# Expert chunks of 6, 6, 6, 6, 5 and 3 groups in place of 6, 6, 6, 6, 6 and 2, with the last group's dispatch placed among expert blocks

### What does this kernel compute?

```python
# x (128, 128, 256), adj (128, 128, 128); W1 (256, 1024), W2 (1024, 256); 8 experts, w1 and w2 (8, 256, 256)
def gnn(x, adj, eps, W1, b1, rms_w, W2, b2):
    agg = eps * x + einsum('bnm,bmd->bnd', adj, x)
    h = einsum('bnd,dh->bnh', agg, W1) + b1
    h = silu(rmsnorm(h, rms_w))
    return einsum('bnh,hd->bnd', h, W2) + b2

def moe(tokens, router_w, w1, b1, w2, b2):          # 16384 tokens, the 2 best of 8 experts
    probs = softmax(tokens @ router_w.T)
    rw, re = top_k(probs, 2)
    rw = rw / max(rw.sum(-1), 1e-12)
    combine = zeros.at[token, re].set(rw)
    out = tokens
    for e in range(8):
        out = out + combine[:, e:e+1] * (gelu(tokens @ w1[e] + b1[e]) @ w2[e] + b2[e])
    return out

x = x + gnn(layernorm(x), adj, ...)
x = x + moe(layernorm(x), ...)
```

### Which lines change?

The last two chunks have five and three groups in place of six and two; `Plan` gives the last chunk's scatters to iteration 32, the first one without graph work, whose blocks now come before and around the last group's norm, logits, routing and placement. In iteration 32 these steps stand at fixed block numbers (`TOKENS_AT` and those beside it). A third `ys` buffer is added. The combines of the tail are handed out by a new rule: none behind the tail's first block, one behind each of the next 8 blocks, none up to block 20, and from there two behind every third block and one behind the others. The work of the blocks is the same, 170 in all.

```diff
@@ -17,13 +17,17 @@
 MASKED = -3.0e38
-CHUNK_GROUPS = (6, 6, 6, 6, 6, 2)
+CHUNK_GROUPS = (6, 6, 6, 6, 5, 3)
 BS = 256
 SCATTER_GROUPS = 3
 TAIL_BLOCKS = 8
 GATHER_LAG = 6
 RES_AHEAD = 4
 FREE = 2
+TAIL_EARLY = 8
+TAIL_AGAIN = 20
+TOKENS_AT, LOGITS_AT, ROUTE_AT, COUNT_AT, PLACE_AT, STAGE_AT = 1, 3, 3, 6, 7, 4
 class Plan:
@@ -51,6 +55,11 @@
             last = g0 + ng - 1
             self.route[last + 1] = c
             it = max(last + 2, free)
+            if last == NG - 1:
+                self.scatter[NG] = list(range(g0, g0 + ng))
+                self.avail.append(NG + 2)
+                continue
             for k in range(0, ng, SCATTER_GROUPS):
                 self.scatter[it] = list(range(g0 + k, min(g0 + k + SCATTER_GROUPS, g0 + ng)))
                 it += 1
@@ -84,7 +93,7 @@
         self.store_after, self.store_end = {}, {}
         last_of = [n0 + nb - 1 for _, _, n0, nb in self.chunks]
         g = 0
-        for it in range(NG + 1):
+        for it in range(NG):
             if g == NG or self.it_of[last_of[self.chunk_of_group[g]]] >= it:
                 continue
             u = list(range(GB * g, GB * g + GB))
@@ -98,9 +107,10 @@
             self.store_end[it] = [g]
             g += 1
         u = GB * g
-        for n in [m for m in range(self.blocks) if self.it_of[m] > NG]:
-            rate = 2 if n > last_of[-2] else 1
+        tail = self.run[NG][0]
+        for n in range(tail, self.blocks):
+            rate = 1 + (n % 3 == 0) if n >= tail + TAIL_AGAIN else int(0 < n - tail <= TAIL_EARLY)
             for _ in range(rate):
                 if u < GB * NG and n >= last_of[self.chunk_of_group[u // GB]] + GATHER_LAG:
                     self.after.setdefault(n, []).append(u)
@@ -229,7 +239,7 @@
     EXPERT_MAX = -(-NTM * P // BS)
     xs_dram = [nc.dram_tensor(f"xs{i}", [ROWS_MAX, D], F32, kind="Internal").ap() for i in range(2)]
-    ys_dram = [nc.dram_tensor(f"ys{i}", [ROWS_MAX, D], F32, kind="Internal").ap() for i in range(2)]
+    ys_dram = [nc.dram_tensor(f"ys{i}", [ROWS_MAX, D], F32, kind="Internal").ap() for i in range(3)]
     x2_dram = nc.dram_tensor("x2d", [NG, P, GB * D], F32, kind="Internal").ap()
     xn2_dram = nc.dram_tensor("xn2d", [NG, P, GB * D], F32, kind="Internal").ap()
     w1_dram = nc.dram_tensor("w1d", [NE, P, 2 * KC * D], F32, kind="Internal").ap()
             c = plan.chunk_of[n]
             k = plan.row_of(n) - plan.chunks[c][2]
-            return dram[c % 2][k * BS:(k + 1) * BS, :].rearrange("(p t) d -> p t d", p=P)
+            return dram[c % len(dram)][k * BS:(k + 1) * BS, :].rearrange("(p t) d -> p t d", p=P)
         def burst(it):
@@ -471,9 +481,9 @@
             def store_block(n):
                 c = plan.chunk_of[n]
-                if c >= 2 and n == plan.chunks[c][2]:
-                    g_end = plan.chunks[c - 2][0] + plan.chunks[c - 2][1]
+                if c >= 3 and n == plan.chunks[c][2]:
+                    g_end = plan.chunks[c - 3][0] + plan.chunks[c - 3][1]
                     sp.wait_ge(S["sum"], g_end * GB)
                 sp.wait_ge(S["yb"], n + 1)
                 sp.dma_start(block_rows(ys_dram, n), yb[:, n % 2, :, :]).then_inc(S[f"ys{n % 2}"], 16)
...
                     sp.wait_ge(S["xn2"], GB * (q + 1))
                     sp.dma_start(xn2_dram[q], xn2[:, :, :].rearrange("p b d -> p (b d)")).then_inc(S["norm_out"], 16)
                     sp.wait_ge(S["res"], GB * (q + 1))
                     sp.dma_start(x2_dram[q], x2[:, :, :].rearrange("p b d -> p (b d)")).then_inc(S["res_out"], 16)
+                def stage_rows(g):
+                    if g >= 3:
+                        sp.wait_ge(S[f"sc{g % 3}"], 128 * (g // 3))
+                    if g == 0:
+                        for s in range(2):
+                            sp.wait_ge(S[f"ew_out{s}"], 16 * NE)
+                    sp.wait_ge(S["norm_out"], 16 * (g + 1))
+                    sp.dma_start(xst[:, g % 3, :, :], xn2_dram[g].rearrange("p (b d) -> p b d", b=GB)).then_inc(S[f"stg{g % 3}"], 16)
+                if 0 <= q < NG - 1:
+                    store_sums()
                 for g in plan.at(plan.res_first, it):
                     load_res(g)
...
+                if it < NG:
+                    for g in plan.at(plan.scatter, it):
+                        stage_rows(g)
                 for n in plan.at(plan.run, it)[:1]:
                     know(plan.first_weights_after(n))
                 for n in plan.turned_first(it):
                     after_turn(n)
-                for n in plan.at(plan.run, it):
+                for k, n in enumerate(plan.at(plan.run, it)):
+                    if it == NG and k == LOGITS_AT:
+                        store_sums()
+                    if it == NG and k == STAGE_AT:
+                        for g in plan.scatter[NG]:
+                            stage_rows(g)
                     m = plan.first_weights_after(n)
                     if m is not None:
                         load_first(m)
@@ -663,18 +685,23 @@
                     if u >= 4:
                         pool.wait_ge(S["sum"], u - 3)
                     for k in range(2):
-                        pool.indirect_dma_start(yg[:, u % 4, k, :], None, ys_dram[c % 2],
+                        pool.indirect_dma_start(yg[:, u % 4, k, :], None, ys_dram[c % 3],
                                                 bass.IndirectOffsetOnAxis(ap=slot[:, c % 3, (g - g0) * GB + b, k:k + 1], axis=0)).then_inc(S[f"yg{u % 4}"], 16)
             def body(it):
                 q, n = it - 1, it + 1
                 if 0 <= q < NG and not burst(q):
                     power_of_sums(q)
-                for g, ts in scatter_halves(q)[4 if burst(q) else 0:]:
+                for g, ts in (scatter_halves(q)[4 if burst(q) else 0:] if q < NG else []):
                     scatter(g, ts)
+                halves = scatter_halves(it)
                 for g in plan.at(plan.combine, it):
                     gather(g)
-                halves = scatter_halves(it)
+                if it == NG:
+                    for g, ts in halves:
+                        scatter(g, ts)
+                if it >= NG:
+                    return
                 if burst(it):
                     for g, ts in halves[:2]:
...
+                if prv and gnn:
                     norm_sums()
                 if gnn:
                     silu(2)
                     high(2)
-                if prv:
+                if prv and gnn:
                     copy_xT(0)
                 if gnn:
                     silu(3)
...
@@ -860,11 +892,18 @@
                         turn_high(t)
                     if k == 3 and nxt and burst(it):
                         copy_rms(n)
-                c = plan.route.get(it)
-                if c is not None:
-                    nt = plan.chunks[c][1] * GB
-                    act.wait_ge(S["ra"], RA * c + RA_GAP)
-                    act.activation(half_tanh[:, 0:nt], gap[:, 0:nt], ACT.Tanh, scale=0.5).then_inc(S["tanh"], 1)
+                    if it == NG:
+                        if k == 0:
+                            norm_sums()
+                        if k == TOKENS_AT:
+                            copy_xT(0)
+                        if k == TOKENS_AT + 1:
+                            copy_xT(1)
+                            residual()
+                        if k == COUNT_AT:
+                            weigh(plan.route[NG])
+                if it < NG and plan.route.get(it) is not None:
+                    weigh(plan.route[it])
             body_first = -1
             split_W(0)
@@ -1097,6 +1136,10 @@
                 routed = plan.route.get(it)
                 placed = plan.route.get(it - 1)
                 late_n = plan.late_out(it)
+                if it >= NG:
+                    routed = None
+                if it > NG:
+                    placed = None
                 def scaled(j):
                     dve.wait_ge(S["hid"], J(g, j))
...
@@ -1157,11 +1200,14 @@
                 if placed is not None:
                     place_slots(placed, 3)
                     place_slots(placed, 4)
-                if prv:
+                def take_logits():
                     c = plan.chunk_of_group[q]
                     t0 = (q - plan.chunks[c][0]) * GB
                     dve.wait_ge(S["logit"], q + 1)
                     dve.tensor_copy(lg[:, t0:t0 + GB, :], X[1][:, 0:GB * NE].rearrange("p (t e) -> p t e", t=GB)).then_inc(S["lg"], 1)
+                if prv and gnn:
+                    take_logits()
                 if gnn:
                     scaled(6)
                 if placed is not None:
@@ -1219,6 +1265,17 @@
                         add_residual(it)
                     if k == 1 and gnn and burst(it):
                         sum_stats(it)
+                    if it == NG:
+                        last = plan.route[NG]
+                        if k == 0:
+                            shift_sums(q)
+                        if k == LOGITS_AT:
```

(28 more changed lines are left out.)

### What did one profiled run look like?

The page is one execution under the profiler, slowest core; times in us unless marked ns, Lnnn a source line. Parts: engine busy times, 40 slices in busy tenths (PEclk is TensorE's granted clock), DMA queues, the critical chain, the costliest instruction groups (busy, mean ns, idle before and its releaser), DMA issues. The chain is left out here.

```text
span 1859.1 us, 33700 instructions
## 1 busy us (share of the span) xinstructions
PE 1663.8 (89%) x11691; PEld 1534.8 (83%) x11691; DVE 1171.7 (63%) x2599; ACT 1100.6 (59%) x1935; POOL 629.7 (34%) x625
## 2 busy tenths in 40 slices
PE   5999998989999999999999999999999997688871
PEld 4788777878999998999988899988899996578771
DVE  3656656645577656667766676786566675365563
ACT  2576566546767666676666766666667664344440
POOL 0100110461000655021476222246512237474265
PEclk8999999989999999999999999999999998798985
DMA  6264522343445656545675655554745468699895
GB/s 212 82 224 148 193 97 95 137 152 123 153 134 170 213 180 221 171 139 174 226 246 203 200 167 168 190 203 184 247 150 173 148 222 285 229 314 310 304 372 177
DMA packets 189960, 359.69 MB, mean 193 GB/s; under 512 B 20528, under 2 KB 98272, under 8 KB 189664
## 3 DMA queue, kind: packets, MB, share of 16 engines
q1 hardware_dynamic: 164976, 290.37, 46.0%
q0 software_dynamic: 24576, 67.14, 10.6%
q10 hardware_dynamic: 240, 0.03, 0.0%
HBM read 344.88 MB, written 154.14 MB: 268 GB/s over the span
## 5 line engine op out<-in xcount | busy, mean ns | idle before, releaser
L1271 PE MATMUL O<-W_hi,act_hi 128*128 128x256 f32 x1024 | 303.3, 296 | 19.7 <-DVE act_lo L1113 19.7
L652 POOL DMA_INDIRECT xs<-late,slot x256 | 262.0, 1023 | 168.9 <-DMA late<-xn2d 94.0
L686 POOL TENSOR_TENSOR rrms<-ms,neg_half 128x4 f32<-128x4 f32 x32 | 36.5, 1141 | 820.1 <-DVE ms L1079 820.1
L666 POOL DMA_INDIRECT late<-ys,slot x256 | 255.6, 998 | 162.3 <-issue 89.0
L1273 PE MATMUL O<-W_hi,act_lo 128*128 128x256 f32 x1024 | 288.3, 282 | 0.0
L1272 PE MATMUL O<-W_lo,act_hi 128*128 128x256 f32 x1024 | 288.2, 281 | 0.0
L1113 DVE TENSOR_TENSOR act_lo<-y,act_hi 128x512 fp32r<-128x512 f32 x256 | 176.5, 689 | 147.9 <-ACT act_hi L755 147.9
L852 ACT ACTIVATE gelu<-F,b_of 128x256 f32<-128x256 f32 x340 | 142.9, 471 | 199.4 <-PE F L1273 163.8
L749 ACT ACTIVATE y<-y,cols 128x512 f32<-128x512 f32 x256 | 182.9, 715 | 91.3 <-DVE y L1108 91.3
L1108 DVE SCALAR_TENSOR_TENSOR y<-A,cols,rb 128x512 f32<-128x512 f32 x256 | 190.2, 747 | 68.7 <-PE A L1273 36.5
L1271 PE MATMUL F<-bT_hi,w_in 128*128 128x256 f32 x680 | 210.1, 309 | 24.2 <-DMA w_in<-w1d 23.2
(11 more groups left out here) (168 smaller groups left out, 3941.9 us busy)
## 6 DMA issues: line engine op xcount, KB each, us to landing
w_in<-w1d SPq DMA_DIRECT2D x170, 512.0 KB
w_in<-w2d SPq DMA_DIRECT2D x170, 512.0 KB
xb<-xs SPq DMA_DIRECT2D x170, 256.0 KB, 3.7
ys<-late SPq DMA_DIRECT2D x170, 256.0 KB
b_in<-b2d SPq DMA_DIRECT2D x170, 128.0 KB
x_in<-in_x_dram SPq DMA_DIRECT2D x32, 512.0 KB, 7.5
xn2d<-xn SPq DMA_DIRECT2D x32, 512.0 KB, 4.2
x2d<-x SPq DMA_DIRECT2D x32, 512.0 KB, 3.0
```

Of the source, the lines that this page charges most:

```text
L652: pool.indirect_dma_start(xs_dram[c % 2], bass.IndirectOffsetOnAxis(ap=slot[:, c % 3, t, k:k + 1], axis=0), xst[:, g % 3, b, :], None).the ...
L666: pool.indirect_dma_start(yg[:, u % 4, k, :], None, ys_dram[c % 2], bass.IndirectOffsetOnAxis(ap=slot[:, c % 3, (g - g0) * GB + b, k:k + 1 ...
L686: pool.tensor_tensor(rrms[:, :], ms[:, 1, :], neg_half[:, :], ALU.pow).then_inc(S["powr"], 1)
L1271: pe.matmul(dst, hi, m_hi, start=start, stop=False, skip_group_check=True)
```

### How fast was the old version?

| what | before |
|---|---|
| time, median of 3 runs | 1862.52 us (1862.31 to 1863.99) |
| time of the profiled execution | 1860.87 us |
| span of the profile | 1859.1 us |
| mean granted TensorE clock, share of full speed | 0.953 |
| PE (TensorE matmul) busy | 1663.8 us, 89% |
| DVE (VectorE) busy | 1171.7 us, 63% |
| ACT (ScalarE) busy | 1100.6 us, 59% |
| POOL (GpSimd) busy | 629.7 us, 34% |

### Did it help?

New time over old: 0.9899, so faster.

| what | before | after |
|---|---|---|
| time, median | 1862.41 us (1862.14 to 1863.99, 4 runs) | 1844.7 us (1839.61 to 1846.86, 4 runs) |
| ratio to before | | 0.9899 (95% interval 0.9878 to 0.992) |
| span of the profile | 1859.1 us | 1845.1 us |
| PE busy | 1663.8 us | 1655.2 us |
| mean granted clock | 0.953 | 0.957 |

The change makes the kernel 17.7 us faster by the medians, 14.0 us by the two profiled spans; the profiled execution of the changed kernel, 1846.86 us, is the longest of its four.

The account below looks back on a forecast made before the run. It took TensorE to bound the graph groups and, behind them, no single engine, with blocks waiting for weights and rows. Tail -61, moved blocks +30, drain +13: -18 us, 1845 us, range 1828 to 1859.

Parts of the forecast that it names:

- Eight blocks move into the graph iterations, +30 us: In iterations 27 to 31: 8 of the 54 tail blocks move there, 28 matmuls each at 0.136 us, +30 us.
- The rows' wait goes: At the fifth chunk's rows: ready when the last graph group is done, so the 14.1 us wait, most of 19.6, goes.
- The wait for the norm goes: In the tail: the 5.3 us wait for the normalised rows should go, as they now come beside blocks.
- The new tail takes 221 us, -61: Behind the last graph group: 46 blocks at 86 + 125 us, plus 10 for start, norm and logits; 221 against 282.
- The drain grows by 13 us for five more tiles: Behind the last block: 17 tiles left, not 12; 5 tiles, two gathers each, 1.29 us apart, +13 us.

### Why the prediction came true, and which of its steps did not

The prediction was 1845 us, faster by 18; measured were 1844.7 us and a gain of 17.7 (ratio 0.9899, interval 0.9878 to 0.992). The sum held, but one of its reasons did not, and two errors of size partly cancelled.

The main cause of the gain is that the fifth chunk's rows are scattered before the graph groups end. A chunk of five groups instead of six is complete one iteration earlier. Its last scatter is issued at 1565.6 us, 7 us ahead of the end of the graph work; before, it was issued at 1595.8, 53 us behind that end, because GpSimd issued scatters and gathers back to back all that time, and TensorE stood still for 14.1 us. The 46 blocks from there on start 20.0 us earlier (1601.1 to 1581.1), run 4.1 us shorter, and the drain gives back 10.1. The new chunk sizes with the new combine rule and the third results buffer, the last group's dispatch left where it was, gave a ratio of 0.9882 (0.9839 to 0.9925), the whole gain. The interleaved dispatch and that buffer with the old chunks gave 1.0008 (0.9988 to 1.0027), nothing. And in the kernel before with eight gathers put behind the scatters (and the third buffer that this needs), the last scatter and the 46 blocks came 7.1 us earlier against the end of the graph work, and the kernel took about 7 us less by the medians (0.9963, 0.9943 to 0.9982); in its one traced execution, the longest of ten, the 46 blocks took those 7 us more. So the gain is shown to lie in the chunk sizes and what goes with them, and the earlier start of the 46 blocks by the traces. The combine rule was not tried apart. It acts behind that start only, so its share is not in the 20.0 us.

Point by point:

- "Eight blocks move into the graph iterations, +30 us": the graph part ended 30.0 us later (1542.5 to 1572.5). Right, though that end varied by 5 to 9 us between traces of the same graph work.
- "The rows' wait goes": the step missed in part. The scatters no longer hold it, but the row load is issued behind the last block's store and lands 6.5 us later, so 8.6 us of wait are left of 19.6.
- "The wait for the norm goes": 5.3 to 0.5 us, right by the row, and worth nothing. With the norm among blocks but the old chunks, TensorE waited instead 4.4 us more for weights ahead of the fifth chunk and 2.0 us more for rows, and the fifth chunk began at 1600.75 us, where it had begun at 1601.08.
- "The new tail takes 221 us, -61": it took 225.7 us, down from 279.8, -54. Its two parts were near: the first 20 blocks, with the chunk's start, norm and logits, took 99.5 us where 96 were put, the other 26 took 126.2 where 125 were. Another 2 us are the old tail's end, read at 1824 where the last matmul ended at 1822.3. The step that failed is the reason, that a block behind the graph groups costs about 5 us because transfers limit it, so that moving eight is a gain. With those eight blocks put back, the tail took only 10.5 us more for 54 blocks than for 46, where that reason asks for some 30 (39 for the blocks, less the 8.6 us wait that they hide), and the kernel was if anything faster (0.9843, 0.9809 to 0.9877). With the same 54 blocks and 1530 matmuls as in the kernel before, that tail took 236.2 us in place of 279.8, at a mean granted clock of 0.96 in place of 0.88. So the mean of 5.2 us per block held stalls, and slow matmuls behind them, that did not belong to the eight blocks. The waits for weights, 34.4 us with 54 blocks and 34.1 with 46, did not go with them either: only 3.1 us lay beside the eight. What sets them is not shown.
- "The drain grows by 13 us for five more tiles": it grew by 10.1, from 36.8 to 46.9. The size was near, the count was the wrong one. What must run behind the last block is the last chunk, whose results end with that block: 12 tiles in place of 8, and 4 x 2 gathers at 1.28 us are 10.2 us. In both kernels its first gather came 7.1 us behind the last matmul. With 12 tiles left in all instead of 17, the drain was still 43.9 us.

So -54 for -61, and +10 for +13: the terms were off by 7 and 3 us the one way and the other. By the profiled spans (-14.0) the sum was 4 us too good; that the medians (-17.7) lie within 1 us of it is luck.

A stall also costs more than its length. In the kernel before, in the 14 us without a matmul and behind them (busy times in the order PE, PEld, DVE, ACT, POOL, then granted clock, DMA share, GB/s):

```profile
1587.00:1601.00 14.00, 0.00 (x0) 0.00 (x0) 4.21 (x22) 0.00 (x0) 7.66 (x8) 0.68 0.49 175
1601.00:1611.00 10.00, 6.99 (x32) 6.41 (x32) 2.67 (x4) 2.66 (x5) 0.00 (x0) 0.60 0.91 317
1611.00:1621.00 10.00, 8.88 (x63) 8.89 (x64) 3.08 (x5) 4.21 (x9) 2.89 (x3) 0.83 0.62 203
1621.00:1631.00 10.00, 10.00 (x87) 10.00 (x86) 5.73 (x10) 6.28 (x13) 7.60 (x8) 1.00 0.92 301
```

In the changed kernel, at the shorter stall:

```profile
1572.50:1581.00 8.50, 0.03 (x1) 0.00 (x0) 0.69 (x1) 0.00 (x0) 4.09 (x5) 0.64 0.95 300
1581.00:1591.00 10.00, 8.37 (x45) 7.46 (x46) 2.82 (x6) 3.74 (x8) 0.00 (x0) 0.62 0.70 265
1591.00:1601.00 10.00, 9.34 (x79) 8.90 (x78) 6.33 (x11) 9.32 (x21) 3.03 (x4) 1.00 0.66 190
```

And with eight blocks put back, where the longest wait for rows is 2.2 us:

```profile
1551.50:1587.00 35.50, 30.02 (x233) 29.00 (x234) 16.91 (x37) 20.17 (x42) 10.54 (x11) 0.95 0.89 307
1587.00:1601.00 14.00, 13.07 (x109) 12.66 (x108) 12.17 (x38) 7.47 (x15) 1.26 (x1) 1.00 0.88 287
1601.00:1611.00 10.00, 8.36 (x69) 7.95 (x68) 8.23 (x21) 5.26 (x11) 5.68 (x6) 1.00 0.88 272
```

In the first 10 us behind the stall the granted clock was 0.60 of full, most of it at the lower level of 1.2 GHz, and TensorE did 32 matmuls in 7.0 us of busy time, where it did 87 in 10 us once the clock was back. Without the stall it did 109 in 14 us at full clock, in the stretch from 1587 to 1601 in which it stood still before. The Trainium skill describes this in "TensorE: Matmul & The Clock Gate", section "HAM oscillation — how this bites in real kernels": a wait for a transfer lets the clock fall, and the work behind it starts cold. The traces agree, with 0.60 and 0.62 behind the two stalls and 1.00 without one.

### What carries over to other kernels?

A mean time per block over a stretch isn't what one block more or less costs there; look for the single instruction behind which both versions hold the same work, and compare when it starts. Where chunks pass through one engine that issues their transfers one after another, find when its last scatter is issued against the end of the work that covers it, and make the chunk that decides it smaller. Count the drain by what can't start before the last block's store, that is by the size of the last chunk, and not by what happens to be left over.

### What did the runs show of the hardware?

GpSimd's indirect transfers came at a nearly steady beat, mostly 1.25 to 1.28 us from one to the next: scatters and gathers alike, and in the drain at a DMA share of 0.54 as behind the graph groups at 0.83. At that beat 32 in a row are 41 us. The Trainium skill, in "GPSIMD Engine Reference", section "When to use GPSIMD", names this engine as the only option for gathers and scatters; all 512 of them stand on it in this trace. A row load of 256 KB took 3.7 us in the median of the page before, but 6.5 us at the fifth chunk's start, when weights and stores were in flight at a DMA share of 0.95.
